# The head of an attention and deformable-convolution kernel: where four engines wait for the opening of the semaphores, and where VectorE prepares the weights

**Profiler page.** How to read it: one execution, slowest core, us unless ns; L and a number is a source line. 1 busy time by engine, 2 the same in 40 slices (tenths; PEclk the granted TensorE clock), 3 DMA queues, 4 the chain that set the end, 5 groups by cost and what they waited for, 6 DMA issues and landing times.

```text
span 2382.2 us, 73210 instructions
## 1 busy us (share of the span) xinstructions
PE 2259.9 (95%) x26668; PEld 1823.1 (77%) x26668; DVE 1807.8 (76%) x3885; ACT 1801.3 (76%) x2968; POOL 1449.4 (61%) x1103
## 2 busy tenths in 40 slices
PE   5999999999999999999999999979898999999992
PEld 2677777777777777777777777768667999999992
DVE  6778877777877777877777777668676887878885
ACT  5788888888888888888888888733376777777774
POOL 3669656666655666665666666685125665666660
PEclk9999999999999999999999999989899999999996
DMA  2878888878988788988877777785135443443437
GB/s 90 191 171 168 177 181 162 175 176 172 180 185 153 175 177 173 177 164 150 172 177 175 177 176 174 174 265 163 29 81 146 121 126 113 125 121 120 123 99 282
DMA packets 1048758, 377.62 MB, mean 159 GB/s; under 512 B 975489, under 2 KB 1035522, under 8 KB 1040386
## 3 DMA queue, kind: packets, MB, share of 16 engines
q1 hardware_dynamic: 1048578, 375.35, 67.7%
HBM read 98.69 MB, written 41.68 MB: 59 GB/s over the span
## 4 chain that ended last, share of the span: by engine, by line
PE 74%; POOL 10%; issue 7%; DVE 3%; DMA 3%; ACT 1%; SPq 0%; POOLq 0%; DVEq 0%; ACTq 0%
PE psum L1116 14%; PE psum L1117 14%; PE psum L1118 14%; POOL probs_split L399 10%; PE psum L1156 7%; PE psum L1158 7%; PE psum L1157 7%; PE psum L1293 5%; PE psum L1272 2%; DMA probsT_dma<-probs_split 2%; PE psum L1142 2%; PE psum L1280 1%; DMA final<-x_scratch 1%; DVE neg_max L776 1%; PE psum L1262 0%
## 5 line engine op out<-in xcount | busy, mean ns | idle before, releaser
L399 POOL TENSOR_TENSOR probs_split<-probs,probs_split 128x896 f16<-128x896 f32 x512 | 966.6, 1888 | 525.2 <-ACT probs_split L571 525.2
L776 DVE TENSOR_REDUCE neg_max<-psum 128x1 f32<-128x1024 f32 x512 | 626.2, 1223 | 308.4 <-PE psum L1118 306.1
L568 ACT ACTIVATE probs<-psum,exp_bias 128x1024 f32<-128x1024 f32 x512 | 570.5, 1114 | 184.2 <-DVE exp_bias L778 183.2
L1156 PE MATMUL psum<-vT_hi,probsT_dma 128*128 128x129 f16 x3584 | 637.6, 221 | 9.5 <-DMA probsT_dma<-probs_split 9.5
L1158 PE MATMUL psum<-vT_hi,probsT_dma 128*128 128x129 f16 x3584 | 637.3, 219 | 0.0
L1157 PE MATMUL psum<-vT_lo,probsT_dma 128*128 128x128 f16 x3584 | 637.2, 218 | 0.0
L571 ACT ACTIVATE probs_split<-probs 128x896 f16<-128x896 f32 x512 | 486.5, 950 | 22.9 <-ACT probs L568 1.0
L507 POOL TENSOR_TENSOR interp<-row_hats,col_hats 128x360 f32<-128x360 f32 x384 | 295.2, 797 | 184.8 <-PE psum L1293 173.9
L1116 PE MATMUL psum<-k_hi,q_hi 128*128 128x512 f16 x1024 | 388.9, 380 | 4.3 <-DVE q_lo L892 2.5
L1117 PE MATMUL psum<-k_lo,q_hi 128*128 128x512 f16 x1024 | 389.1, 380 | 0.0
L1118 PE MATMUL psum<-k_hi,q_lo 128*128 128x512 f16 x1024 | 389.1, 380 | 0.0
(11 more groups left out here) (177 smaller groups left out, 4911.8 us busy)
## 6 DMA issues: line engine op xcount, KB each, us to landing
xt_windows<-xt_scratch SPq DMA_DIRECT2D x192, 320.0 KB
xt_scratch<-zeros_f SPq DMA_DIRECT2D x28, 576.0 KB, 4.3
probsT_dma<-probs_split SPq DMA_TRANSPOSE x512, 3.5
x_residual<-x SPq DMA_DIRECT2D x128, 64.0 KB, 2.4
x_scratch<-x_out SPq DMA_DIRECT2D x128, 64.0 KB, 2.1
x_rows<-x_scratch SPq DMA_DIRECT2D x32, 256.0 KB, 3.4
xt_scratch<-xt_stage SPq DMA_DIRECT2D x128, 64.0 KB
final<-x_scratch SPq DMA_DIRECT2D x16, 512.0 KB, 10.0
```

The lines of the kernel that those rows point to most:

```text
L399: po.tensor_tensor(PH[j][:, 1, :], P[:, j, 0:128 * DT[j]], PH[j][:, 0, :], ALU.subtract).then_inc(s["pl"], 1)
L568: act.activation(P[:, j, :], sc, ACT.Exp, bias=NB[:, par, j:j + 1]).then_inc(s["exp"], 1)
L776: ve.tensor_reduce(NM[:, par, j:j + 1], sc, AX.X, ALU.max, negate=True).then_inc(s["mx"], 1)
L1156: pe.matmul(dst, th, Vh[:, p, v, 0:129], start=n == 0, stop=False)
```

**Old kernel.**

- median of 3 runs: 2383.05 us (2382.85 to 2387.11)
- the profiled execution: 2383.99 us, span 2382.2 us
- PE busy: 2259.9 us (95%)
- DVE, ACT, POOL busy: 1807.8 (76%), 1801.3 (76%), 1449.4 us (61%)
- first work of DVE and PE: 6.92 and 6.94 us after the start of the span
- first matmul of q, k, v (L1116): 22.03 us
- 0.2% of the median: 4.77 us

**Reference program.**

```python
h = group_norm(x, norm_w, norm_b)                  # 32 groups of 4 channels
qkv = einsum('bchw,dc->bdhw', h, qkv_w) + qkv_b
q, k, v = split(qkv.reshape(B, 3 * C, N), 3, axis=1)
attn = softmax(einsum('bcn,bcm->bnm', q, k) * C ** -0.5)
out = einsum('bnm,bcm->bcn', attn, v)
out = einsum('bchw,dc->bdhw', out, proj_w) + proj_b
x = x + out
...
```

**Patch.** The waits for s_open on ScalarE, VectorE and TensorE are gone, one on each; the one on SyncE stays, behind its first loads. GpSimd writes its two constants into SM before it opens the semaphores. VectorE still scales the q weights first, then takes the statistics and gn_channel; the copy of the weight product and the q bias stand before gn_group, the low halves of the weights and the projection bias between gn_group and gn_affine. TensorE waits for the finished weights behind the norm's matmul. The load of the constants stands between the second and the third quarter of the image.

```diff
@@ sync
             for i in range(4):
+                if i == 2:
+                    sp.dma_start(CN[:, :], consts[:, 0:K_LO]).then_inc(s_k, 16)
                 sp.dma_start(XIN[:, 1024 * i:1024 * i + 1024], x[0, :, 1024 * i:1024 * i + 1024]).then_inc(s_xq[i], 16)
-            sp.dma_start(CN[:, :], consts[:, 0:K_LO]).then_inc(s_k, 16)
             sp.dma_start(WF[:, W_A:W_ALL], weights[:, W_A:W_ALL]).then_inc(s_wb, 16)
             sp.wait_ge(s_open, 1)
@@ gpsimd
+            po.memset(SM[:, 0:1], -0.5).then_inc(s_pz, 1)
+            po.memset(SM[:, 1:2], 1.0).then_inc(s_pz, 1)
             for k in s:
                 po.sem_inc(s[k], OPEN)
             for k in s_xo + s_xs + s_tr:
                 po.sem_inc(k, OPEN)
             po.sem_inc(s_open, 1)
             po.memset(OW[:, :, :, :], 0.0).then_inc(s_pz, 1)
-            po.memset(SM[:, 0:1], -0.5).then_inc(s_pz, 1)
-            po.memset(SM[:, 1:2], 1.0).then_inc(s_pz, 1)
@@ scalar
-            act.wait_ge(s_open, 1)
             act.wait_ge(s_set, 2)
             act.activation(WH[:, 0:H_2], WF[:, 0:H_2], ACT.Copy).then_inc(s_wh, 1)
@@ vector
-            ve.wait_ge(s_open, 1)
             ve.wait_ge(s_w, 16)
             link(ve.tensor_scalar(WF[:, 0:C], WF[:, 0:C], float(C) ** -0.5, None, ALU.mult))
-            ve.wait_ge(s_bp, 2)
-            link(ve.tensor_copy(WF[:, 2 * C:3 * C], PS[:, 6, 0:C]))
-            link(ve.tensor_scalar(SM[:, 2:3], vec(V_BQ), float(C) ** -0.5, None, ALU.mult))
             low = CL[:, 0:K_SH - K_LO].rearrange("p (q k) -> p q k", q=GPI)
-            ve.wait_ge(s_wh, 1)
-            link(ve.tensor_tensor(WL[:, 0:H_2], WF[:, 0:H_2], WH[:, 0:H_2], ALU.subtract))
-            ve.tensor_tensor(SM[:, 3:4], PS[:, 7, 0:1], vec(V_BP), ALU.add).then_inc(s_ws, 1)
-            ve.wait_ge(s_ws, 1)
...
             for c in range(NCH):
                 gn_stats(0, c)
             gn_channel(0)
+            ve.wait_ge(s_bp, 2)
+            link(ve.tensor_copy(WF[:, 2 * C:3 * C], PS[:, 6, 0:C]))
+            link(ve.tensor_scalar(SM[:, 2:3], vec(V_BQ), float(C) ** -0.5, None, ALU.mult))
             gn_group(0, 0)
+            ve.wait_ge(s_wh, 1)
+            link(ve.tensor_tensor(WL[:, 0:H_2], WF[:, 0:H_2], WH[:, 0:H_2], ALU.subtract))
+            ve.tensor_tensor(SM[:, 3:4], PS[:, 7, 0:1], vec(V_BP), ALU.add).then_inc(s_ws, 1)
+            ve.wait_ge(s_ws, 1)
             gn_affine(0)
@@ tensor
-            pe.wait_ge(s_open, 1)
             pe.wait_ge(s_w, 16)
             pe.matmul(PS[:, 7, 0:1], WF[:, W_PROJ:W_PROJ + C], vec(V_BV), start=True, stop=True).then_inc(s_bp, 1)
             pe.matmul(PS[:, 6, 0:C], WF[:, 2 * C:3 * C], WF[:, W_PROJ:W_PROJ + C], start=True, stop=True).then_inc(s_bp, 1)
-            pe.wait_ge(s_ws, 1)
             pe.wait_ge(s_k, 16)
...
             group_means(0, 0)
+            pe.wait_ge(s_ws, 1)
```

**Outcome.** The kernel needs nearly the same time, 0.27% less.

| | before | changed |
|---|---|---|
| median, first comparison (13 executions each) | 2383.73 us (2382.64 to 2387.85) | 2377.51 us (2375.02 to 2382.91) |
| ratio, 95% interval | | 0.9973 (0.9965 to 0.9981) |
| the profiled execution, its span | 2383.99, 2382.2 us | 2377.51, 2375.6 us |
| first work of DVE | 6.92 us | 3.43 us |
| last statistic ends, gn_affine starts | 16.19, 18.98 us | 11.79, 14.90 us |

The account below looks back on a forecast made before the run. The prediction took a VectorE chain behind GpSimd's semaphore opening to bound the first 20 us, then the image's landing. Gaining 4.5 us less 1.05 us, about 3.4 us off 2383 us, it forecast 2379.7 us, range 2377.3 to 2382.3 us.

Parts of the forecast that it names:

- the wait for the opening bounds the head: First 20 us: VectorE idles until GpSimd opens the semaphores at 6.92 us; with that wait removed, statistics wait for the image.
- The end of the statistics: Head, VectorE: last quarter lands at 10.5 us, two statistics of 0.605 us remain, ending at 11.7 us, 4.5 us earlier.
- the constants ahead of the last two quarters cost 0.6 us: Image loading: constants going ahead of the last quarter delay its landing by 0.6 us, from about 9.9 to 10.5 us.
- the way to a slower kernel: Constants hold the last quarters up several us and GpSimd's and VectorE's work overlaps worse: 2389 us; chance of slower 0.05.
- the preparation would cost 1.05 us inside the norm's steps: Between statistics and gn_affine: preparation is longer than the 2.07 us there, so gn_affine starts about 1.05 us later relative to statistics.
- the sum: Whole head: 4.5 us from earlier statistics less 1.05 us for the preparation, about 3.4 us gained.
- the 1.81 us that VectorE had waited for ScalarE: Weights' preparation: 1.81 us of its 3.08 us was waiting for ScalarE; gn_group's short steps fit into that wait.
- nothing behind the head would magnify the gain: Behind the norm: first q, k, v matmuls follow directly, nothing magnifies or hides 3.4 us, 0.14%; chance within 0.2% 0.82.
- the way past 0.2%: Norm's steps: ScalarE's part is already done when VectorE comes to it, gaining over 0.2%; chance of faster 0.13.

**Why the time fell, and where the prediction was right and wrong.**

The main cause: in the kernel before, VectorE stood idle until GpSimd had added 64 to 74 semaphores, one after the other (the about 90 named ahead of the prediction is too many), at 6.92 us, and then had the weights to prepare before the first statistic at 11.35 us. Without that wait it starts at 3.43 us, and the statistics end with the landing of the image's last quarter, at 11.79 us instead of 16.19 us. Taking away the three waits alone, with order and loads as they were, brought the first q, k, v matmul from 22.03 to 17.76 us and gained 5.2 us by the ratio. What lies behind follows the head: delaying the norm of the changed kernel until its first q, k, v matmul stood at 22.85 us took the gain away (ratio to the kernel before 1.0004, 0.9995 to 1.0013; by the medians 2382.46 against 2383.47 us). In the traces the head gained 4.07 us once and 2.8 us once, depending on when that last quarter landed.

- That the wait for the opening bounds the head, and that loads would bound it afterwards: right. In the kernel before, VectorE's statistics never wait; in the six traces of the other kernels each wait in them ends on a load of the image. The end of the statistics was put at 11.7 us and was 11.79 us in the first trace of the changed kernel, but 13.06 us in the second.
- That the constants ahead of the last two quarters cost 0.6 us: too little, and too sure of one landing. The last quarter landed at 9.97, 10.32 and 10.60 us in the three traces with the constants behind the image, and at 10.48, 11.14, 11.54, 11.74 and 11.93 us in the five with them ahead. The means are 1.1 us apart, of which 0.5 us is the later issue (3.09 against 2.62 us). The prediction took the landing time of one trace as fixed, where the same load of the same program landed 1.3 us apart in two executions (10.48 and 11.74 us). The several us of delay that it named as the way to a slower kernel did not come. Moving the constants was not tried alone.
- That the preparation would cost 1.05 us inside the norm's steps: wrong, and this is the term of the sum that failed. It cost 0.32 us: from the end of the statistics to gn_affine 14.90 - 11.79 = 3.11 us against 18.98 - 16.19 = 2.79 us. (The prediction's own numbers give 3.08 - 2.07 = 1.01 us.) The prediction carried over the 1.81 us that VectorE had waited for ScalarE, 1.28 us of which were the load of the activation table. In the four traces in which ScalarE has two waits ahead of its first activation, the load ran behind the copied weights, at 8.64 us in both traces of the kernel before, at 13.86 and at 14.24 us; in the four with one wait it ran at 0.76 us. Putting back ScalarE's second wait, which is over by then, brought the load back behind the copied weights, at 13.86 us, and 0.52 us onto the path. The preparation then cost 0.85 us (16.49 - 12.85 = 3.64 us against 2.79 us), near what was forecast.

  Without the load between the copy and the high halves, the low halves were not the last thing gn_affine waited for: the weights' last step ended at 14.58 us, and gn_affine waited for GpSimd's power until 14.90 us. That power took 0.72 us in the three traces in which VectorE makes the low halves beside it and 0.55 us in the five others. These 0.17 us are half of the 0.32 us; why the power took longer was not tried. The Trainium skill, "ScalarE: Activation LUTs", section "What ACT_TABLE_LOAD costs", states about 1283 ns for the load, and the 1.28 us of all eight traces agree; it adds about 1380 ns of drain for a switch of sets. Behind this load, the only one of the program, no such time shows: the activation followed its end within 0.02 us (load from 13.86 us for 1.28 us, activation at 15.15 us).
- That nothing behind the head would magnify the gain, so that it would be 3.4 us and stay within 0.2%: the first comparison went past it, 0.27% (0.19% to 0.35%), or 6.4 us by the ratio. The head gave 4.40 us at the end of the statistics, less the 0.32 us, which leaves the 4.1 us of the first q, k, v matmul. So 0.7 us of the 3.0 us that the sum missed are the term above, and the other 2.3 us are not in the head. The mechanism, a head that moves and a rest that doesn't, fits the delayed kernel; the assumption that the medians of two sets of executions differ by the head alone did not hold. From the first q, k, v matmul on, five of the eight traced executions, of four kernels, had the same mean granted clock of 0.982 and took 2356.3 to 2357.8 us, whatever had been done to the head; a sixth, with its clock at 0.980, took 2360.2 us, and that was the trace of the kernel before from the first comparison. One stretch of 3.4 us at 1.2 GHz in a stage bound by TensorE cost it 1.7 us: the same work took 5.76 us there and 4.09 us in the changed kernel. Among executions of equal granted clock the two kernels differ by 3.4 us at 0.980, 4.0 us at 0.981, 4.5 us at 0.982 and 2.7 us at 0.983, all comparisons taken together. That is near the head's gain, but part of it compares executions of different comparisons.
- The forecast that the way past 0.2% would be ScalarE's part being done when VectorE comes to it: it was done, at 13.27 us with the low halves starting at 13.84 us, but putting the table load back cost only 0.52 us. It isn't what carried the time past 0.2%.

What stays open is the exact size. One comparison gave 6.4 us (4.5 to 8.3), another, on another chip, 2.1 us (-1.0 to 5.2); their mean is 4.3 us, which fits the head's 2.8 to 4.1 us. Whether the true effect lies above or below 4.8 us, 0.2%, these runs don't settle. Nor do they settle whether the half-clock stretch near 73 us, which stands in both traces of the kernel before and in none of the six of the other kernels, belongs to that kernel. If it does, it is 1.7 us more for the change, and the rest behind the head does move. A delayed head at 22.85 us didn't bring it. In the second of the two traces another stretch, between 20 and 50 us (granted clock 0.94 in the first trace, 1.00 in the second), was missing, so that the total from the first q, k, v matmul on was 2357.7 us, as in the changed kernel.

The products of q, k and v also begin slow, which the granted clock in the rows, 1.00 there, does not show. The Trainium skill, "TensorE: Matmul & The Clock Gate", section "What's actually happening", calls the number of slow matmuls at a kernel's start variable from run to run. The traces agree: the first 6 of the 128x512 matmuls took longer than the later 0.38 us in one trace of the kernel before and the first 9 in the other, the first 7 and the first 4 in the two of the changed kernel.

And the change itself is more than was needed. With only the three waits taken away, and order and loads as they were, the kernel took 2378.44 us (ratio 0.9978, 0.9968 to 0.9987), with the first q, k, v matmul at 17.76 us against 17.96 and 19.21 us: the preparation hides under the image's loading just as well. With only the new order and the constants moved it took 2379.13 us (0.9986, 0.9977 to 0.9996), with the matmul at 19.93 us. Both parts go after the same idle time in front of the image's landing, so their gains don't add up.

**What to carry to other kernels.**

When a wait at the head goes, the bound becomes the next thing that arrives, here the last quarter of a load: work that fits in front of that landing is free where it is, and need not be moved behind it. Look at what stands between a wait and the instruction it guards: here a table load ran behind a wait that was meant for the activation when there were two waits, and ahead of it when there was one. For a change worth 0.2%, compare executions at equal granted clock, and in the traces the same work behind the change, not the same microseconds, before explaining the last 2 us.

**What the runs showed of the hardware.**

- One load of 512 KB, the first quarter of the image, issued at 1.21 us in both traces of the changed kernel, let its statistics start at 5.42 us in one and at 6.55 us in the other; the slowest quarter took 7.4 us in the first. So a head bound by loads varies by over 1 us where one bound by engines repeats within 0.01 us (22.03 and 22.04 us).
- The executions of one unchanged program on one core spread from 2377.39 to 2390.75 us in 29 executions. The mean time falls with the granted clock, in 46 executions on two chips: 2385.05, 2384.02, 2381.69 and 2379.23 us at 0.980, 0.981, 0.982 and 0.983.
- GpSimd's power on a 128x1 column took 0.72 us in the three traces in which VectorE subtracted a 128x384 tile beside it, and 0.55 us in the five others.
